# A two-layer network on one core: scan by halves, routing constants, norm shares, convolution order and last tile rearranged

**Profiler page.** One profiled execution on the slowest core, in us unless ns is written; L12 is line 12 of the kernel. 1 busy time (PEld: TensorE's weight loads), 2 busy tenths in 40 slices (PEclk: granted clock), 3 DMA queues, 4 the chain that ended last, 5 costly groups with the idle time before them and its releaser, 6 DMA issues.

```text
span 1064.7 us, 21285 instructions
## 1 busy us (share of the span) xinstructions
PE 942.0 (88%) x5840; PEld 780.9 (73%) x5841; DVE 627.9 (59%) x1782; ACT 418.8 (39%) x1124; POOL 469.2 (44%) x619
## 2 busy tenths in 40 slices
PE   5873679999979999999999999359589999999995
PEld 4221669999979989999999999259456667667663
DVE  5868735555434545545024545421578889999983
ACT  6545623443424434444444434442223333333331
POOL 1013033443424434444344443320258888888863
PEclk8977789999989999999999999759789999999998
DMA  5039836676869999775977764620000000000000
GB/s 180 2 128 358 257 124 198 174 213 197 190 201 263 299 290 271 207 214 162 281 229 209 212 196 121 188 46 2 1 1 10 20 15 15 15 15 15 15 20 20
DMA packets 126018, 148.33 MB, mean 139 GB/s; under 512 B 52556, under 2 KB 104600, under 8 KB 125336
## 3 DMA queue, kind: packets, MB, share of 16 engines
q1 hardware_dynamic: 111288, 128.67, 38.2%
q0 software_dynamic: 13680, 19.05, 9.7%
q10 hardware_dynamic: 1008, 0.13, 0.1%
HBM read 120.18 MB, written 31.84 MB: 143 GB/s over the span
## 4 chain that ended last, share of the span: by engine, by line
PE 78%; DVE 9%; SPq 3%; DMA 3%; ACT 3%; issue 2%; POOL 1%; DVEq 0%; POOLq 0%; ACTq 0%
PE bank L1001 23%; PE bank L1011 21%; PE bank L1159 14%; PE bank L1185 8%; PE bank L1171 2%; DVE stats L1318 2%; PE bank L1099 2%; DMA W<-in_L_ffn_w 2%; PE bank L1110 1%; DVE W L1261 1%; PE bank L1030 1%; PE bank L1089 1%; DVE X L1327 1%; SPq L381 1%; PE bank L1118 1%
## 5 line engine op out<-in xcount | busy, mean ns | idle before, releaser
L1001 PEld LDWEIGHTS bank<-X,W 128*128 128x128 f32 x2272 | 268.6, 194 | 13.7 <-issue 9.3
L1001 PE MATMUL bank<-X,W 128*128 128x128 f32 x2272 | 269.6, 278 | 8.8 <-DMA W<-in_L_ffn_w 7.7
L1011 PE MATMUL bank<-W,X 128*128 x1136 | 257.0, 379 | 0.7 <-DVE X L1444 0.7
L1011 PEld LDWEIGHTS bank<-W,X 128*128 128x128 f32 x1136 | 210.3, 190 | 26.8 <-issue 1.1
L503 POOL DMA_INDIRECT x_rows<-X,scatter_ids x71 | 114.5, 1613 | 260.7 <-ACT X L742 113.5
L729 ACT ACTIVATE X<-bank,b1T 128x128 f32<-128x128 f32 x568 | 161.7, 368 | 103.4 <-PE bank L1001 102.8
L1444 DVE TENSOR_TENSOR X<-bank,X 128x256 f32<-128x256 f32 x71 | 30.2, 425 | 269.3 <-PE bank L1011 269.3
L1159 PE MATMUL bank<-W 128*128 128x352 f32 x512 | 161.6, 470 | 0.9 <-ACT W L790 0.9
L1433 DVE SCALAR_TENSOR_TENSOR W<-kac,W 128x64 f32<-128x64 f32 x511 | 146.1, 286 | 16.5
L1159 PEld LDWEIGHTS bank<-W 128*128 128x128 f32 x512 | 97.3, 195 | 51.2 <-issue 3.8
L742 ACT ACTIVATE X<-X 128x256 f32<-128x256 f32 x71 | 36.1, 509 | 204.6 <-DVE X L1444 204.6
(11 more groups left out here) (233 smaller groups left out, 1085.7 us busy)
## 6 DMA issues: line engine op xcount, KB each, us to landing
W<-in_L_ffn_w SPq DMA_DIRECT2D x79, 1024.0 KB, 5.6
x_rows<-X SPq DMA_DIRECT2D x16, 512.0 KB, 8.4
X<-in_L_attn_x SPq DMA_DIRECT2D x8, 512.0 KB, 8.9
t_rows<-k_rows SPq DMA_DIRECT2D x4, 1024.0 KB, 9.5
R<-t_rows SPq DMA_DIRECT2D x4, 1024.0 KB, 8.4
X<-x_rows SPq DMA_DIRECT2D x8, 512.0 KB, 7.4
out<-X SPq DMA_DIRECT2D x32, 128.0 KB, 1.7
v_rows<-W SPq DMA_DIRECT2D x3, 1024.0 KB, 11.2
```

What stands on the lines that cost most here:

```text
L1001: last = nc.tensor.matmul(bank(2 + 2 * k + hb)[:, P * q:P * q + P], w1_cur[k][:, kt, (4 * hb + q) * P:(4 * hb + q + 1) * P], xgT[k][:, kt, ...
L1011: last = nc.tensor.matmul(bank(6)[:, 0:D], hT[k][:, q, :], W2[:, bass.ds(e * (HT * D) + q * D, D)], start=(q == 0), stop=(q == HT - 1))
```

**Old kernel.**

| what | value |
|---|---|
| median of three runs | 1067.33 us (1062.72 to 1068.16) |
| profiled execution, its own time | 1066.39 us |
| span of the profiled execution | 1064.7 us |
| mean granted TensorE clock | 0.94 |
| PE busy | 942.0 us, 88% |
| DVE busy | 627.9 us, 59% |
| POOL busy | 469.2 us, 44% |
| ACT busy | 418.8 us, 39% |

**Task.**

```python
x = layernorm(x + ssm(x))        # depthwise conv of 4 taps, projection to 16 deltas, 32 B, 32 C,
                                 # softplus, scan over the 1024 tokens, y = C * h @ Wout + b_out
x = layernorm(x + moe(x))        # softmax gate over 8 experts, top 2, 256 -> 1024 -> 256 with relu
x = layernorm(x + longconv(x))   # 64 kernels from companion matrices, causal convolution over 1024
x = layernorm(x + fp4_ffn(x))    # gate and up 256 -> 704, silu, down 704 -> 256; every operand
                                 # quantized to FP4 in blocks of 16 and scaled back
```

**Patch.** The scan stage computes the square of softplus times A on VectorE instead of ScalarE, takes over the last batch's B rows from ScalarE, and multiplies each half of the scan by C right behind its scan. On VectorE the second batch's convolution now stands ahead of the sums of the bias rows. GpSimd makes the routing constants ahead of the first norm's roots instead of behind them. The ranks come from the running sums over all tiles and a matrix of -1 and 0; the subtraction before them and one small product go. One in four groups of one-hots carries the token number in its low part. In the second norm ScalarE takes 3 or 4 of 4 tiles, and 2 in the last group. In the convolution two quads of the first direct products, and half of the third batch's leave products, move to other places in the chain; the last batch's adds are split into the first four tiles and the rest. For the last tile the rounding of h is shared by GpSimd and VectorE in columns 0 to 383 and 384 to 703.

```diff
 # constants
+FIRST = 4
+HSPLIT = 3 * P
+LN2_ACT = (3, 4, 3, 4, 3, 4, 3, 2)
 # gpsimd
-            for g in range(NT // 4):
-                roots(g, "ln1_var", "ln1_root", lambda v: step_rows(v, g))
             pool.wait_ge(s("scanC_ready"), 2)
             nc.gpsimd.iota(r_first, ...)
             ...
             nc.gpsimd.memset(r_reset[:, :, 0:1], 0.0).then_inc(s("route_consts"), 1)
+            for g in range(NT // 4):
+                roots(g, "ln1_var", "ln1_root", lambda v: step_rows(v, g))
...
+                if ahead > 0:
+                    round_h(i, k)
+                else:
+                    pool.wait_ge(s("hq_summed"), i + 1)
+                    cols = lambda v, f=1: v[:, 0:HSPLIT // f]
+                    rounded(cols(hq[k]), cols(hq_w[k]), cols(hq_m[k]), cols(hq_scale[k], FB), HSPLIT).then_inc(s("hq_ready"), 1)
...
-            for i in range(4):
+            for i in range(3):
                 root3(i, i % 2)
             for i in range(3):
                 round_x(i, i % 2)
+                if i == 0:
+                    root3(3, 1)
 # scalar
-                nc.scalar.activation(s_y[:, own], s_v[:, own], ACT.Square, bias=half3, scale=a_neg).then_inc(s("dA_square"), 1)
                 nc.scalar.activation(scanA[:, own], s_v[:, own], ACT.Exp, scale=a_neg).then_inc(s("Abar_ready"), 1)
-            rows_in(B - 1, 1, rowB)
...
-                nc.scalar.activation(own, own, ACT.Relu, bias=1.0, scale=-1.0).then_inc(s("act_lo"), 1)
+                for i in range(2):
+                    tok = slice(2 * g + i, 2 * g + i + 1)
+                    last = nc.scalar.activation(own[:, i, :, :], own[:, i, :, :], ACT.Relu, bias=r_tok[:, tok], scale=r_ntok[:, tok])
+                last.then_inc(s("act_lo"), 1)
             for g in range(UNITS // HG):
+                if g % LO_ACT == LO_ACT - 1:
+                    continue
...
-                ln_apply(g, "ln2_root", "x2_ready", range(4 * g, 4 * g + 3))
+                ln_apply(g, "ln2_root", "x2_ready", range(4 * g, 4 * g + LN2_ACT[g]))
...
-            for i in range(NT - 4, NT + 1):
-                tile(i, i % 2, ahead=NT - 1 - i)
-            out_apply(NT - 1, 1)
+            for i in range(NT - 4, NT):
+                tile(i, i % 2, ahead=NT - 1 - i, behind=2 if i < NT - 1 else 1)
+            h_evac_last(NT - 1)
+            for i in range(NT - 3, NT):
+                out_apply(i, i % 2)
 # tensor
-            nc.tensor.matmul(bank(0)[:, 0:NT * E], r_ones, r_up, start=True, stop=False)
-            nc.tensor.matmul(bank(0)[:, 0:NT * E], before, r_M, start=False, stop=True)
-            last_tile = slice((NT - 1) * E, NT * E)
-            nc.tensor.matmul(bank(1)[:, 0:E], r_ones, r_up[:, last_tile], start=True, stop=False)
-            nc.tensor.matmul(bank(1)[:, 0:E], r_ones, r_M[:, last_tile], start=False, stop=True).then_inc(s("ranks_done"), 1)
+            sums = r_exc.rearrange("p (e t) -> p t e", e=E)
+            nc.tensor.matmul(bank(1)[:, 0:E], r_ones, sums[:, NT - 1, :], start=True, stop=True)
+            nc.tensor.matmul(bank(0)[:, 0:NT * E], before, r_M, start=True, stop=False)
+            nc.tensor.matmul(bank(0)[:, 0:NT * E].rearrange("p (t e) -> p t e", e=E), r_ones, sums, start=False, stop=True).then_inc(s("ranks_done"), 1)
...
             for b in range(BATCHES):
+                if b == 0:
+                    direct(0, 0, 1)
                 carry(b, 0)
-                if b:
-                    leave(b - 1)
+                if b == 0:
+                    direct(0, 1, 2)
+                else:
+                    leave(b - 1, 0, QUAD if b < BATCHES - 1 else QUAD // 2)
                 carry(b, 1)
                 if b + 1 < BATCHES:
                     enter(b + 1)
+                else:
+                    leave(b - 1, QUAD // 2, QUAD)
                 carry(b, 2)
-                direct(b)
-            leave(BATCHES - 1)
+                direct(b, 2 if b == 0 else 0, QUAD)
+            leave(BATCHES - 1, 0, QUAD)
...
+            pe.wait_ge(s("conv_read"), 4 * BATCHES + 1)
             qx_cols(0, 0)
 # vector
             convolve(0)
+            convolve(1)
             dve.wait_ge(s("pool_consts"), 6)
             dve.wait_ge(s("cols_in"), 16 * 6 * B)
             link(V.tensor_reduce(at_bias, ...))
             ...
             V.tensor_tensor(b_rows[:, 2:3], b_rows[:, 2:3], at_bias, ALU.add).then_inc(s("rows_bias"), 1)
-            convolve(1)
...
+            dve.wait_ge(s("proj_done"), XC)
+            rows_late(XC - 1, 2, rowC)
             for h, own in enumerate(halves):
                 V.scalar_tensor_tensor(out=s_u[:, own], ...).then_inc(s("soft_arg"), 1)
+            dve.wait_ge(s("proj_done"), B)
+            rows_late(B - 1, 1, rowB)
+            rows_late(B - 1, 2, rowC)
...
+            dve.wait_ge(s("soft_plus"), 2)
             for h, own in enumerate(halves):
-                dve.wait_ge(s("dA_square"), h + 1)
+                link(V.tensor_scalar(s_y[:, own], s_v[:, own], a_neg, 1.5, ALU.mult, ALU.add))
+                link(V.tensor_tensor(s_y[:, own], s_y[:, own], s_y[:, own], ALU.mult))
                 V.tensor_scalar(s_y[:, own], s_y[:, own], 1.0 / 6.0, 0.625, ALU.mult, ALU.add)
...
+                if h == 0:
+                    link(V.tensor_copy(h_half, scanC[:, L // 2 - 1:L // 2]))
+                V.tensor_tensor(scanC[:, own], scanC[:, own], rowC[:, own], ALU.mult).then_inc(s("scanC_ready"), 1)
...
-            V.tensor_tensor(te(r_up), et(r_exc).rearrange("p e t -> p t e"), te(r_M), ALU.subtract).then_inc(s("picked"), 1)
...
-            link(V.scalar_tensor_tensor(out=r_tf[:, 0, :], in0=tab, scalar=-1.0, in1=r_tf[:, 1, :], op0=ALU.add, op1=ALU.add))
-            V.tensor_copy(table_id[:, :], r_tf[:, 0, :]).then_inc(s("table_ready"), 1)
+            V.scalar_tensor_tensor(out=table_id[:, :], in0=tab, scalar=-1.0, in1=r_tf[:, 1, :], op0=ALU.add, op1=ALU.add
+                                   ).then_inc(s("table_ready"), 1)
...
             for n in range(BATCHES):
                 dve.wait_ge(s("conv_done"), n + 1)
+                add_conv(n, 0, NT if n < BATCHES - 1 else FIRST)
...
-            for i in range(4):
+            for i in range(3):
                 variance(in_var(i, i % 2))
+            add_conv(BATCHES - 1, FIRST, NT, ((1, 1),))
             for i in range(3):
                 ...
+                if i == 0:
+                    variance(in_var(3, 1))
+                    add_conv(BATCHES - 1, FIRST, NT, ((0, 0), (0, 1), (1, 0)))
+            dve.wait_ge(s("conv_read"), 4 * (BATCHES + 1))
...
+            h_product(NT - 1, k)
+            h_blocks(NT - 1, k)
+            for lo, hi in ((0, HSPLIT), (HSPLIT, FI)):
+                ...
+                for j in range(7):
+                    n = blocks_step(j, n, *h)
+            n = step(V.tensor_tensor(cols(hq_w[k]), cols(hq_w[k]), cols(hq_m[k]), ALU.subtract))
+            V.tensor_tensor(blocks(cols(hq[k])), blocks(cols(hq_w[k])), ..., ALU.mult).then_inc(s("hq_last"), 1)
+            for i in range(NT - 3, NT):
                 add_down(i, i % 2)
+                dve.wait_ge(s("ln4_root"), i - 1)
                 variance(out_var(i, i % 2))
```

More of the change, by code:

```diff
@@ L166, in build @@
         a_inv = carve(R, at, 1)
-        half3 = carve(R, at, 1)
+        h_half = carve(R, at, 1)
         a_mask = carve(R, at, 1).bitcast(I32)
@@ L191, in build @@
         r_prod = R[:, at[0] - 4 * NT * E:at[0] - 2 * NT * E]
-        r_up = r_slot
         r_red = carve(R, at, 4, NT)
@@ L205, in build @@
         r_nlo = carve(R, at, 2, NT)
+        r_ntok = carve(R, at, NT)
         r_places = carve(R, at, P)[0:TAB, :]
@@ L446, in _ @@
             nc.gpsimd.memset(woB, 0.0).then_inc(s("rows_clear"), 1)
-            nc.gpsimd.memset(before, 1.0).then_inc(s("pool_step"), 1)
+            nc.gpsimd.memset(before, 0.0).then_inc(s("pool_step"), 1)
             nc.gpsimd.memset(xT[:, :, :, 0:1], 0.0).then_inc(s("padded"), 1)
@@ L452, in _ @@
             pool.wait_ge(s("pool_step"), 2)
-            nc.gpsimd.affine_select(out=before, in_=before, compare_op=ALU.is_gt, fill=0.0, base=0,
+            nc.gpsimd.affine_select(out=before, in_=before, compare_op=ALU.is_gt, fill=-1.0, base=0,
                                     pattern=[[1, P]], channel_multiplier=-1).then_inc(s("pool_consts"), 1)
@@ L457, in _ @@
             nc.gpsimd.memset(neghalf[:, :], -0.5).then_inc(s("pool_consts"), 1)
-            nc.gpsimd.memset(half3, 1.5).then_inc(s("pool_consts"), 1)
+            nc.gpsimd.memset(h_half, 0.0).then_inc(s("pool_consts"), 1)
             nc.gpsimd.memset(woG, 0.0).then_inc(s("pool_consts"), 1)
@@ L478, in _ @@
             nc.gpsimd.iota(r_tok, pattern=[[P, NT]], base=1, channel_multiplier=1,
+                           allow_small_or_imprecise_dtypes=True).then_inc(s("route_consts"), 1)
+            nc.gpsimd.iota(r_ntok, pattern=[[-P, NT]], base=-1, channel_multiplier=-1,
```

(113 more changed lines are left out.)

**Forecast.** The prediction followed the chain of waits between engines through six changed places and summed 0.3 - 4.2 - 1.5 - 1.9 - 2.3 - 3.6 = -13.2 us, so 1054 us, range 1047 to 1061.

**Outcome.** The kernel now needs 1.2% less time.

The change took 1053.56 us in the median of four runs (1052.18 to 1057.11), the kernel before 1067.74 us on the same chip (1062.72 to 1069.83). The medians lie 14.2 us apart. The ratio over the runs is 0.9879 with a 95% interval from 0.9835 to 0.9923, which is 13 us saved, 8 to 18 us by the interval. The profiled execution took 1054.94 us; its span is 1053.1 us, 11.6 us shorter than before, and the mean granted clock 0.947.

The account below looks back on a forecast made before the run.

Parts of the forecast that it names:

- Last tile: Last layer's end: VectorE and GpSimd share the rounding, half the down product skips a whole-tile evacuation wait; 3.6 us saved.
- First tiles of the last layer: Behind the convolution: adds of 2.49 us shrink to four short ones, first blocks skip the fourth variance; 2.3 us saved.
- Second norm: Second norm: three of eight VectorE applies and one of the last group's three ScalarE applies go; 1.5 us saved.
- Convolution: Convolution: three evacuation waits of 0.9 us filled, two of them with work worth 0.5 us; 1.9 us saved.
- First stage: Up to the first norm: projections end 4.4 us later, the shorter scan stage gives nearly all back; 0.3 us lost.
- Routing: Routing: constants, rank subtraction, small matmuls, last copy and a quarter of the token-number scalings go; 4.2 us saved.
- The rank products: Routing: two small matmuls come off; 0.4 us saved.
- the scalings of the one-hots by token number: Routing: eight scalings of 0.31 us go, the split Relu costs 0.4 us back; 2.0 us saved.
- The way to a slower kernel that was named: Scan stage: TensorE, idle longer before project(0), runs five products at the lower clock, 18 us more, 1072 us; slower 0.05.

Follow-up runs that it names:

- the late parts alone: The kernel before with only the changes to second norm, convolution, first tiles and last tile of the last layer; 1055.45 us in the median, ratio 0.9895.

**Why the forecast of 1054 us came out, and where its terms did not.**

The forecast was 13.2 us less, 1054 us; measured were 14.2 us less, 1053.6 us. The main cause of the gain is the code behind the expert stage: with the late parts alone the kernel took 1055.5 us against 1067.8, and the parts ahead of the expert stage give nothing net. In the traces the first expert down product even starts 0.7 us later than before (152.56 against 151.82 us), and the late code is worth about 9 us: 4.0 at the last tile, 2.2 in the first tiles of the last layer, 1.4 in the second norm, 1.4 in the convolution.

- Last tile, forecast 3.6 us from sharing the rounding of h and from a down product that waits less, measured 4.0. From the last steady down product on the chain of waits to the last ScalarE apply it takes 27.3 to 27.4 us in the three traces without the edits and 23.4 in those with them. VectorE rounds the last 320 of h's 704 columns itself (0.50 and 0.50 us) where GpSimd took 1.67 and 1.38 us for the whole, and the down product no longer waits in its middle (2.91 instead of 4.75 us). The share has a price: VectorE's steps ahead of the rounding end 16.2 us after the last steady down product instead of 14.6. Behind them it takes 1.6 us instead of 5.3 to the down product, partly because the outputs of the tiles before, which stood between them on GpSimd and ScalarE, now come after it. Together this was the largest single gain.
- First tiles of the last layer, forecast 2.3 us from splitting the adds behind the convolution, measured 2.2. From the adds behind the convolution to the first steady down product the three traces without the edits took 37.9, 35.8 and 36.3 us, the six with them 33.5 to 35.9, a mean of 36.7 against 34.4. The mechanism was right, the size too: two pairs of traces in which the first gate and up product ran at the same pace (7.77 and 7.80 us, 6.45 and 6.49 us) differ by 2.0 and 2.4 us. The one pair of before and after shows 3.9 us, because that product, which begins at the lower clock, took 7.77 us before and 6.67 after.
- Second norm, forecast 1.5 us from applies moved between VectorE and ScalarE, measured 1.4 in every trace (21.2 against 19.8 us). VectorE set the pace of the eight groups, and three of its applies less, plus one ScalarE apply less at the end, came back at nearly full value.
- Convolution, forecast 1.9 us, measured 1.4 where the clock rises early in both (49.68 against 48.29 us): 0.9 for the direct products in the two ScalarE copies at the start, which TensorE used to wait for (forecast 1.0), and 0.5 for the split of the third batch's leave products (forecast 0.9). The split did fill the third wait of 0.91 us, but the last batch's direct products now wait 0.32 us for VectorE's adds of the batch before. The remaining 3.5 us of the pair of traces is the clock: the profiled execution of the kernel before ran the first 12.8 us of its convolution at the lower level, a second execution of the same code only 3.2 us. The forecast did not have this term, and the runs do not show it to be an effect of the change: with these two copies filled and nothing else changed the kernel was between 4 us faster and 2 us slower.
- First stage, forecast 0.3 us lost, as what the scan's edits gain against what the moved convolution costs; measured 0.5, in traces whose start of the first norm differs by 1.2 us with the same code (71.7 to 72.9 us in five). Moving the second batch's convolution ahead of the bias sums makes ScalarE wait for them (5.2 us idle), and TensorE's first projection stands behind ScalarE's copy in program order. The step held: the last projection ended 5.2 us later, where 4.4 had been forecast (the transposes ahead of the first projection took 1.94 instead of 1.16 us, at the lower clock), and with that one edit undone the first norm starts 5.4 us earlier and the kernel takes 1049.3 us. The change would have been some 4 us faster without it.
- Routing, forecast 4.2 us saved, measured nothing at the first expert tile: this is the step that failed. The constants (1.0 us), the subtraction (0.6) and the small copy (0.2) do come off. The rank products give nothing of their 0.4: from VectorE's last step ahead of them to its next one it takes 3.0 us instead of 2.9. The one-hots, from ScalarE's first to the last product, take 19.2 us instead of 18.7. So the table is ready 1.3 us sooner after the first norm's start than before, and the first expert products, longer at the lower clock (6.79 us instead of 5.29), take 1.5 us back. They are longer in all four traces with the new routing: there the clock rose 7.2 to 7.4 us after the expert stage's first transposes, and in the five with the old routing 4.3 to 5.3; why, no run tested. The forecast priced the scalings of the one-hots by token number, a quarter of which are skipped, as 2.0 us off ScalarE's chain and did not ask what ends the stage next: with ScalarE out of the way TensorE, at the lower granted clock until near 123 us, ended it. With the scalings put back the table was read 62.45 us after the first norm's start, with them skipped 62.93 us after it: the term measured 0.5 us lost.
- The way to a slower kernel that was named, TensorE staying at the lower clock through the five products behind the first projection, did not come: the clock rose 3.4 us into the first projection, as it did before the change (3.3 us), and the groups of products behind it took 3.6 us each, as before.

So the sum was hit partly by luck. Routing's 4.2 us did not come, and what the edits gave in the traces is about 9 us behind the expert stage and 0.7 lost ahead of it, where the forecast had 13.2. That lies within the interval of 8 to 18 us, but short of the 14.2 between the medians; how often executions of the kernel before take the late rise, and so whether the clock explains the other 5 to 6, stays open. The expert stage was not shown to be a part of it: its code is unchanged, and from first to last down product it took 510.5 to 516.5 us in four traces with the new first stage and 510.7 to 511.6 in five with the old one.

The page "TensorE: Matmul & The Clock Gate" of the Trainium skill says in its Part 1 that a clock gate sets TensorE's clock by how busy the engine has been. The traces agree in kind: after each stretch in which TensorE stood idle, before the one-hots, the convolution or the last layer, the granted clock was 0.50 of full speed (1.2 GHz), and it rose to 1.00 (2.4 GHz) only after some microseconds of work.

**What to carry to other kernels.**

Work that moves earlier on one engine moves everything behind it on that engine, and a small result queued there can be what two other engines wait for: look for the consumers of what is pushed back, not only for the idle time that is filled. When the last instruction of a stage is taken off one engine, name the engine that ends the stage next and price it at the clock that it will have. Look at the end of a pipeline, where one tile passes through all engines alone: here sharing and splitting its work gave 4.0 of the about 9 us.

**What the runs showed of the hardware.**

The granted clock of the same convolution code rose 12.8 us after its first product in one execution and 3.2 us in another, and that alone made 3.5 us of difference. Near its start TensorE waits twice for a copy by ScalarE, 1.0 us each. In the five traces in which other products fill these waits it rose 3.3 to 5.9 us after the first product, in the other two with the waits 3.4 and 3.8. The expert stage, with the same code in all kernels, differed by up to 6 us between traces; the waits that the chain names there are for weight DMAs, and the longest DMA piece on the chain was 11.5 us in the kernel before, 13.1 in the change and 13.7 where the stage took longest.
